# An attention and Fourier layer on one core: x1's columns from a transposed copy of x, scaled and shifted by GpSimd, in place of TensorE's turns

## The chip, the cores and the metric

One core of one Trainium2 chip. The time is that of one execution on the device, in microseconds; of the kernel before the median of three runs is given.

## The reference

The input x has 16384 rows (8 batches of 2048) of 512 float32 numbers. Cut to what matters:

```python
x1 = layernorm(x)
q, k, v = elu(x1 @ Wq.T + bq) + 1, elu(x1 @ Wk.T + bk) + 1, x1 @ Wv.T + bv     # 16 heads of 32
kv = einsum('nshd,nshm->nhmd', k, v)                                            # per batch and head
z = 1 / einsum('nlhd,nhd->nlh', q, k.sum(axis=1) + 1e-6)
hs = (q @ kv * z) @ Wd.T + bd + x1
h = layernorm(hs, 1e-12) * gamma + beta
x2 = x + layernorm(h)
out = x2 + layernorm(real(ifft(fft(layernorm(x2)) @ W)) + bias)
```

The FFT part is one 512x512 matrix (called m), made at the start. Every product is done as a split product: each operand is written as a high part (rounded by ScalarE's copy) and a low part (operand minus high part), and three matmuls replace one.

## The kernel before

The 16384 rows are 128 tiles of 128 rows. Four tiles are a group (32 groups), 16 tiles a batch. `step(t)` is the work of one group: it projects q and k of group t and sums the outer products of k and x1 (`outer_kx`), and it takes group t - 4 (`LAG`) through attention, the two layer norms and the Fourier matrix (`attention`, `transpose_x3`, `ffn`). A batch's sums must be complete before its attention, hence the lag; a step that opens a batch (`boundary`) has the batch's extra work (`copy_kx`, `sum_k`, `kv_blocks`, `kvw_*`, the new denominators).

Each engine has its own list of calls per step, `step_inner` and `step_boundary`, written out in the order in which that engine performs them, and hand-written lists for the first two groups and for the last two. An engine does its list strictly in order; semaphores connect the engines. SP issues all DMAs in one such list.

How x1 is made. `load_xa` brings tile m of x (two buffers). VectorE takes its moments (`stats_1`, line 1039, `moments_1`, line 1045), GpSimd the scale r1 and the shift nm1 (`scales_1`), ScalarE writes x1f (`make_x1f`, line 612, five buffers). From x1f two things are made. First, rows as they are: `x1_high` and `x1_low` (line 379) into x1_hl, the operand of `outer_kx`. Second, columns: `transpose_x1` (TensorE, four transposes of 128x128, line 1897) turns the tile into the PSUM bank `t_ps`; `x1t_hi` (ScalarE) and `x1t_low` (VectorE, line 1051) read that bank into x1_T, the operand of `project_q` (which wants all four tiles of a group) and `project_k` (one tile). Column 511 of x1f is 1 and meets the bias, which stands in the weights' last row.

`t_ps` is one bank. It serves x1's turns, x3's turns (`transpose_x3`, line 2009, read by line 1208) and the spread of the denominators (`spread_z`, line 1975, read by line 1112). `turns_free` waits until the last turn has been read.

The chain of a tile in the second half: `attention` (TensorE), `residual` (VectorE, 1138), `stats_h`, `moments_h`, `scale_h` (GpSimd), `centre_h` (1159) and `affine_h` (1167), `stats_u`, `moments_u`, `scale_u`, `normalise_u` (1174), `add_x` (1192), `stats_x`, `moments_x`, `scales_x`, `make_x3` (ScalarE, 690), `transpose_x3`, `x3t_hi`, `x3t_low` (1208), `ffn` (TensorE), `square_y` (ScalarE), `scale_y` (GpSimd), `finish` (1214), `store`. `attention(n)` waits for `finish` of tile n - 3, since both use bank 6. GpSimd also makes `q_low` (line 386). Lines 1885 to 1887 are the three matmuls of every split product; VectorE's `k_low` is line 1071, and `q_feature` line 1059.

Of the kernel before, what the change touches and what calls it, by code (L numbers as in the profile page):

```python
# [14 lines left out]
LAG = 4  # L15
AHEAD = 4
# [21 lines left out]
def tile_ok(n):  # L38
    return 0 <= n < NT
# [15 lines left out]
def build(nc, x, wq, wk, wv, wd, rows, bd, gamma, beta, wr, wi, fbias, dft, back, consts, spread_f, out):  # L55
    with ExitStack() as ctx:
# [21 lines left out]
        x1f = sb("x1f", [P, 5, D])  # L78
# [11 lines left out]
        z_hi = sb("z_hi", [P, D], F32R)  # L90
# [14 lines left out]
        r1, nm1 = sb("r1", [P, NT]), sb("nm1", [P, 4])  # L105
# [7 lines left out]

        late_xb = [xa[:, 0, :], xa[:, 1, :], xb[:, 0, :], xb[:, 1, :], xb[:, 2, :]]
        kv_T = kx_T[:, 0, :].rearrange("p (c n) -> p c n", c=C)
# [8 lines left out]
        row_bc, m_sb, fb = late[:, 4:7, :], late[:, 4:6, :], late[:, 6, :]  # L124
# [16 lines left out]
        def x2_buf(n):  # L141
            return x2[:, n % 3, :] if n < LATE else x1f[:, (n - LATE) % 5, :]
# [23 lines left out]
        def z_bank(u, s):  # L166
# [10 lines left out]
        xbl_in, outl_st = sems("xbl_in", 5), sems("outl_st", 5)  # L177
        xa_in, xb_in, out_st, wd_in = sems("xa_in", 2), sems("xb_in", 3), sems("out_st", 3), sems("wd_in", 2)
# [13 lines left out]
            sem(n) for n in "h_ok bnh_ok mvh_ok c_ok a_ok bnu_ok mvu_ok u_ok x2_ok bnx_ok mvx_ok x3lo fin_ok".split())  # L192

# [11 lines left out]
        def _(sp):  # L205
            def load_xa(m):
                if tile_ok(m):
                    wait(sp, x1f_ok, m - 1)
                    sp.dma_start(xa[:, m % 2, :], x[m * P:(m + 1) * P, :]).then_inc(xa_in[m % 2], 16)

            def load_xb(n):
                if tile_ok(n):
                    if n < LATE:
                        wait(sp, x2_ok, n - 2)
                    elif n < LATE + 2:

                        sp.wait_ge(x1f_ok, NT)
                    else:

                        sp.wait_ge(*x2_made(n - 5))  # L220
# [26 lines left out]
            sp.dma_start(wr_sb, chunked(wr)).then_inc(wr_in, 16)  # L247
            load_xa(4)
            load_xa(5)
            sp.dma_start(row_bc[:, 2, :], rows[2].partition_broadcast(P)).then_inc(row_in[2], 16)  # L250
            sp.dma_start(w_vT[:], chunked(wv)).then_inc(wv_in, 16)
            load_xa(6)
            load_xa(7)
            sp.dma_start(cosm, chunked(dft[0])).then_inc(cos_in, 16)
            sp.wait_ge(wless, 6)
            sp.dma_start(wi_sb, chunked(wi)).then_inc(wi_in, 16)
            sp.dma_start(sinm, chunked(dft[1])).then_inc(sin_in, 16)
            sp.dma_start(backm, chunked(back)).then_inc(back_in, 16)
            sp.dma_start(spread_sb[:], spread_f).then_inc(spread_in, 16)
            sp.dma_start(bd16[:], bd.partition_broadcast(P)).then_inc(bd_in, 16)  # L260
            sp.dma_start(beta_bc[:], beta.partition_broadcast(P)).then_inc(bc_in, 16)
            load_wd(0, 0)
            load_wd(0, 1)

            def step_inner(t):
                s, m = t - LAG, 4 * t
                n = 4 * s
                load_xa(m + 4)
                load_xa(m + 5)
                load_xa(m + 6)  # L270
                store(n - 4)
                load_xa(m + 7)
                load_xb(n + 1)
                load_xb(n + 2)
                store(n - 3)
                load_xb(n + 3)
                store(n - 2)
                load_xb(n + 4)
                store(n - 1)
# [1995 lines left out]
```

## Time and profile before

| | |
|---|---|
| median of three runs | 2154.87 us (2153.91 to 2158.31) |
| profiled execution | 2154.43 us, its span 2152.6 us |
| TensorE busy | 2067.1 us, 96% |
| VectorE busy | 1602.6 us, 74% |
| ScalarE, GpSimd busy | 993.5 and 993.4 us, 46% each |
| mean granted clock of TensorE | 0.993 |

A busy time counts overlapping instructions once. The rows name engines PE (TensorE), DVE (VectorE), ACT (ScalarE), POOL (GpSimd) and SP; out<-in gives the program's names without buffer numbers, and "x_T" stands for x1_T and x3_T alike; "x4" is a count. In brackets, or behind the bar, stands the time for which the engine was idle just before, and what it waited for.

### The profile page before, as it was taken

Reading aid. Unit: us, or ns where it says so; the run is one execution under the profiler, and the core shown is the slowest. Engines: PE = TensorE matmul, PEld = TensorE weight load, DVE = VectorE, ACT = ScalarE, POOL = GpSimd, SP = SyncE. Lnnn points to the kernel's source line nnn. Section 1 sums busy time; section 2 is a strip of 40 time slices with the busy share of each in tenths; the row PEclk is TensorE's granted clock in tenths of the full one; section 3 lists DMA queues with packets and bytes.
Section 4 is the critical chain, followed back from the end, with each engine's and each line's share of the span. In section 5 each row is a group of like instructions: output and inputs, shape, how many; then the busy total and the mean of one; then the engine's idle time right before and its main releaser. Section 6 shows DMA issues by size and latency. Waiting matters only on the chain.

```text
span 2152.6 us, 28832 instructions
## 1 busy us (share of the span) xinstructions
PE 2067.1 (96%) x9568; PEld 1643.1 (76%) x9568; DVE 1602.6 (74%) x2756; ACT 993.5 (46%) x1773; POOL 993.4 (46%) x1827
## 2 busy tenths in 40 slices
PE   5999999999999999999999999999999999998786
PEld 4877777877778777777787777787787878786564
DVE  6444777778777877778777787778877787777785
ACT  4444444444444544444454444444444445443233
POOL 2122445545444454444555354454544444543576
PEclk9999999999999999999999999999999999999899
DMA  6102111121111111121111211112111111111111
GB/s 211 38 20 60 35 49 45 55 64 55 59 50 55 54 55 55 50 77 42 45 54 51 69 58 45 55 40 69 59 49 60 45 55 59 50 40 50 35 59 59
DMA packets 65569, 120.03 MB, mean 56 GB/s; under 512 B 6928, under 2 KB 8592, under 8 KB 65424
## 3 DMA queue, kind: packets, MB, share of 16 engines
q1 hardware_dynamic: 65424, 118.21, 17.5%
q8 instruction: 78, 1.28, 0.3%
q14 instruction: 67, 0.55, 0.1%
HBM read 84.62 MB, written 33.55 MB: 55 GB/s over the span
## 4 chain that ended last, share of the span: by engine, by line
PE 49%; DVE 25%; POOL 16%; issue 6%; ACT 3%; DMA 0%; ACTq 0%; DVEq 0%; POOLq 0%
PE bank L1885 14%; PE bank L1887 14%; PE bank L1886 14%; POOL q_hl L386 4%; DVE late L1192 2%; DVE bn L1039 2%; DVE late L1167 2%; DVE k_f L1065 2%; DVE x_T L1051 2%; DVE late L1214 2%; POOL r L321 2%; DVE bnu L1180 2%; POOL rsh L321 1%; PE bank L2009 1%; PE bank L1897 1%
## 5 line engine op out<-in xcount | busy, mean ns | idle before, releaser
L379 POOL TENSOR_TENSOR x_hl<-x1f,x_hl 128x512 fp32r<-128x512 f32 x128 | 165.8, 1295 | 207.1 <-ACT x_hl L605 207.1
L386 POOL TENSOR_TENSOR q_hl<-q_T,q_hl 128x512 fp32r<-128x512 f32 x128 | 167.6, 1310 | 165.3 <-ACT q_hl L605 164.4
L1885 PE MATMUL bank<-w_m,x_T 128*128 128x512 f32 x512 | 208.8, 408 | 16.8 <-DVE x_T L1208 16.6
L1885 PE MATMUL bank<-kvw,q_hl 128*128 128x512 f32 x512 | 210.2, 411 | 8.0 <-POOL q_hl L386 4.5
L1885 PE MATMUL bank<-x_T,w_qT 128*128 128x512 f32 x512 | 210.3, 411 | 1.9 <-DVE x_T L1051 1.4
L1885 PE MATMUL bank<-w_kT,x_T 128*128 128x512 f32 x512 | 208.2, 407 | 1.5 <-DVE q_T L1059 1.5
L1885 PE MATMUL bank<-k_hl,x_hl 128*128 128x512 f32 x512 | 206.1, 403 | 1.2 <-DVE k_hl L1071 1.2
L1887 PE MATMUL bank<-w_m,x_T 128*128 128x512 f32 x512 | 204.4, 399 | 0.0
L1886 PE MATMUL bank<-w_m,x_T 128*128 128x512 f32 x512 | 204.2, 399 | 0.0
L1887 PE MATMUL bank<-kvw,q_hl 128*128 128x512 f32 x512 | 203.6, 398 | 0.0
L1886 PE MATMUL bank<-kvw,q_hl 128*128 128x512 f32 x512 | 203.4, 397 | 0.0
L626 ACT ACTIVATE e_q<-bank 128x512 f32<-128x512 f32 x128 | 76.6, 599 | 272.2 <-PE bank L1887 237.7
L1887 PE MATMUL bank<-x_T,w_qT 128*128 128x512 f32 x512 | 201.4, 393 | 0.0
L1886 PE MATMUL bank<-x_T,w_qT 128*128 128x512 f32 x512 | 201.4, 393 | 0.0
L1887 PE MATMUL bank<-w_kT,x_T 128*128 128x512 f32 x512 | 200.7, 392 | 0.0
L1887 PE MATMUL bank<-k_hl,x_hl 128*128 128x512 f32 x512 | 200.5, 392 | 0.0
L1886 PE MATMUL bank<-w_kT,x_T 128*128 128x512 f32 x512 | 199.6, 390 | 0.0
L1886 PE MATMUL bank<-k_hl,x_hl 128*128 128x512 f32 x512 | 199.5, 390 | 0.0
L605 ACT ACTIVATE x_T<-bank 128x512 fp32r<-128x512 f32 x256 | 149.8, 585 | 98.6 <-PE bank L2009 94.0
L605 ACT ACTIVATE k_hl<-k_f 128x512 fp32r<-128x512 f32 x128 | 80.9, 632 | 189.7 <-DVE k_f L1065 189.3
L1167 DVE SCALAR_TENSOR_TENSOR late<-late,rsh,beta_bc 128x512 f32<-128x512 f32 x120 | 91.8, 765 | 85.6 <-POOL rsh L321 84.9
L612 ACT ACTIVATE x1f<-xa,nm,r 128x511 f32<-128x511 f32 x128 | 103.8, 811 | 94.9 <-POOL x_hl L379 47.7
(151 smaller groups left out, 4999.2 us busy)
## 6 DMA issues: line engine op xcount, KB each, us to landing
xa<-x_dram SPq DMA_DIRECT2D x134, 256.0 KB, 2.8
late<-x_dram SPq DMA_DIRECT2D x122, 256.0 KB, 2.6
out_dram<-late SPq DMA_DIRECT2D x114, 256.0 KB, 2.1
w_d<-wd_dram SPq DMA_DIRECT2D x32, 256.0 KB, 2.9
out_dram<-x1f SPq DMA_DIRECT2D x14, 256.0 KB, 2.0
q_T<-wq_dram SPq DMA_DIRECT2D x1, 1024.0 KB, 7.7
kx_T<-wk_dram SPq DMA_DIRECT2D x1, 1024.0 KB, 5.5
late<-wr_dram SPq DMA_DIRECT2D x1, 1024.0 KB, 8.7
```

The costliest lines, as they stand in the source:

```text
L321: return pool.tensor_tensor(rs, ve, mhalf[:], ALU.pow).then_inc(rs_done, 1)
L379: pool.tensor_tensor(x1_hl[:, m % 2, 1, :], x1f[:, m % 5, :], x1_hl[:, m % 2, 0, :], ALU.subtract).then_inc(x1lo_ok, 1)
L386: pool.tensor_tensor(q_hl[:, n % 2, 1, :, :], q_T[:, s % 5, :, i * P:(i + 1) * P], q_hl[:, n % 2, 0, :, :], ALU.subtract).then_inc(qlo_ok, 1)
L605: return act.activation(dst, src, ACT.Copy)
L612: act.activation(x1f[:, m % 5, 0:LAST], xa[:, m % 2, 0:LAST], ACT.Identity, bias=nm1[:, m % 4:m % 4 + 1], scale=r1[:, m:m + 1]).then_inc(x ...
L626: act.activation(e_q[:], mm_ps[m % 2][:], ACT.Relu, scale=-1.0).then_inc(rq_ok, 1)
L1039: dve.bn_stats(bn1[:, j, :], xa[:, j, :]).then_inc(bn1_ok, 1)
L1051: dve.tensor_tensor(x1_T[:, 1, :, i * P:(i + 1) * P], t_ps[:].rearrange("p (c n) -> p c n", c=C), x1_T[:, 0, :, i * P:(i + 1) * P], ALU.su ...
L1167: dve.scalar_tensor_tensor(out=h_buf(n), in0=h_buf(n), scalar=rsh[:, j:j + 1], in1=beta_bc[:], op0=ALU.mult, op1=ALU.add).then_inc(a_ok, 1)
L1885: pe.matmul(dst, left_hi, right_hi, start=start, stop=False, **kw)
L1886: pe.matmul(dst, left_hi, right_lo, start=False, stop=False, **kw)
L1887: return pe.matmul(dst, left_lo, right_hi, start=False, stop=stop, **kw)
```

## The change

The host gives a second input, `xt`, in which each tile of x is transposed: 128 partitions (a column within its chunk) by 4 chunks by 128 rows. For all tiles but the first four (`FIRST`):

- SP loads the transposed tile into `x_T` (two buffers). It stores the tile's scales (one number per partition, r1, and one, nm1) into `scratch` in DRAM and loads them back as two rows of 128 numbers, broadcast to all partitions (`row_rn`).
- GpSimd multiplies `x_T` by the row of scales and adds the row of shifts, in place (`scale_xt`, `shift_xt`).
- `x1t_hi` and `x1t_low` read `x_T` in place of the PSUM bank, in two instructions each: chunks 0 to 2, and 127 partitions of chunk 3. The partition that holds the 1 is set once at the start.
- TensorE has no `transpose_x1`.

Beside this: `make_x1f` no longer reads xa. A further load of x (`load_xc`) brings the tile to `x1f` (three buffers instead of five), where it is normalised in place, later than before (`make_x1f(m + 2)` in step t, where it was m + 4). The moments and scales are made earlier (`stats_1(m + 8)` where it was m + 4). `z_hi` is gone: `z_high` writes z_all, which `z_low` reads and overwrites. `row_bc` moves to another buffer, so that `wi` is loaded without waiting. SP has one `step` for all groups, and the lists of all engines are in a new order. The tail's x2 buffers include `x_T`.

The diff at its core:

```diff
+FIRST = TPG
-        x1f = sb("x1f", [P, 5, D])
+        x1f = sb("x1f", [P, 3, D])
+        x_T = sb("x_T", [P, 2, C, P])
+        row_rn = sb("row_rn", [P, 2, 2, P])
+        scratch = nc.dram_tensor("scratch", [4, 2, P, 1], F32).ap()
...
+            def load_xc(m):
+                if tile_ok(m):
+                    wait(sp, x1lo_ok, m - 2)
+                    if 3 <= m < FIRST + 3:
+                        sp.wait_ge(x1t_ps, m - 2)
+                    sp.dma_start(x1f[:, m % 3, 0:LAST], x[m * P:(m + 1) * P, 0:LAST]).then_inc(xc_in[m % 3], 16)
+            def load_xt(m):
+                if tile_ok(m):
+                    if m >= FIRST + 2:
+                        sp.wait_ge(xtlo, m - 1)
+                    sp.dma_start(x_T[:, m % 2].rearrange("p c n -> p (c n)"), xt[m]).then_inc(xt_in[m % 2], 16)
+            def scales_out(m):
+                if tile_ok(m):
+                    sp.wait_ge(nm1_ok, m + 1)
+                    wait(sp, xt_ok, m - 3 - FIRST)
+                    sp.dma_start(scratch[m % 4, 0], r1[:, m:m + 1]).then_inc(rn_out[m % 2], 16)
+                    sp.dma_start(scratch[m % 4, 1], nm1[:, m % 12:m % 12 + 1]).then_inc(rn_out[m % 2], 16)
+            def scales_in(m):
+                if tile_ok(m):
+                    sp.wait_ge(rn_out[m % 2], 32 * ((m - FIRST) // 2 + 1))
+                    wait(sp, xt_ok, m - 1 - FIRST)
+                    sp.dma_start(row_rn[:, m % 2].rearrange("p a n -> p (a n)"),
+                                 scratch[m % 4].rearrange("a p o -> (a p o)").partition_broadcast(P)).then_inc(rn_in[m % 2], 16)
...
 SP, the start
             load_xa(0)
+            load_xc(0)
             load_xa(1)
+            load_xc(1)
             sp.dma_start(cst[:], consts).then_inc(cst_in, 16)
             sp.dma_start(wq_sb, chunked(wq)).then_inc(wq_in, 16)
             sp.dma_start(row_bc[:, 0, :], rows[0].partition_broadcast(P)).then_inc(row_in[0], 16)
+            load_xc(2)
             load_xa(2)
             load_xa(3)
+            load_xc(3)
             sp.dma_start(wk_sb[:], chunked(wk)).then_inc(wk_in, 16)
...
 SP, one step for all groups
+            def step(t):
+                s, m = t - LAG, 4 * t
+                n, b = 4 * s, s // 4
+                load_xb(n - 1)
+                store(n - 5)
+                if t:
+                    load_xc(m + 2)
+                scales_out(m + 6)
+                load_xa(m + 8)
+                scales_out(m + 7)
+                load_xa(m + 9)
+                scales_in(m + 6)
...
+                load_xb(n)
+                store(n - 4)
...
+                    load_xc(m + 3)
+                load_xt(m + 6)
+                load_xb(n + 1)
+                store(n - 3)
+                load_xt(m + 7)
+                scales_in(m + 7)
+                scales_out(m + 8)
+                load_xa(m + 10)
+                scales_out(m + 9)
+                load_xa(m + 11)
+                load_xc(m + 4)
+                load_xt(m + 8)
+                scales_in(m + 8)
+                load_xb(n + 2)
+                store(n - 2)
+                load_xc(m + 5)
+                load_xt(m + 9)
+                scales_in(m + 9)
...
 GpSimd
+            def scale_xt(m):
+                if tile_ok(m):
+                    pool.wait_ge(xt_in[m % 2], 16 * ((m - FIRST) // 2 + 1))
+                    pool.wait_ge(rn_in[m % 2], 16 * ((m - FIRST) // 2 + 1))
+                    pool.tensor_tensor(x_T[:, m % 2], x_T[:, m % 2], row_rn[:, m % 2, 0:1, :].broadcast_to([P, C, P]),
+                                       ALU.mult).then_inc(xs_ok, 1)
+            def shift_xt(m):
+                if tile_ok(m):
+                    pool.wait_ge(xs_ok, m + 1 - FIRST)
+                    pool.tensor_tensor(x_T[:, m % 2], x_T[:, m % 2], row_rn[:, m % 2, 1:2, :].broadcast_to([P, C, P]),
+                                       ALU.add).then_inc(xt_ok, 1)
...
 GpSimd, second half of step_inner
                 scales_x(n - 1)
+                scale_xt(m + 6)
+                shift_xt(m + 6)
                 x1_low(m + 2)
                 q_low(n + 2)
+                scale_xt(m + 7)
                 scale_h(n)
+                shift_xt(m + 7)
+                scales_1(m + 10)
+                scales_1(m + 11)
+                scale_y(n - 2)
                 scale_u(n)
-                scale_y(n - 2)
                 x1_low(m + 3)
+                scale_xt(m + 8)
                 scales_x(n)
+                shift_xt(m + 8)
                 q_low(n + 3)
                 scale_h(n + 1)
+                scale_xt(m + 9)
                 scale_u(n + 1)
+                shift_xt(m + 9)
                 scale_y(n - 1)
...
 GpSimd, the start
             scales_1(0)
+            x1_low(0)
             scales_1(1)
...
 ScalarE
             def make_x1f(m):
                     act.wait_ge(nm1_ok, m + 1)
-                    wait(act, x1t_ps, m - 4)
-                    wait(act, x1lo_ok, m - 4)
-                    act.activation(x1f[:, m % 5, 0:LAST], xa[:, m % 2, 0:LAST], ACT.Identity, bias=nm1[:, m % 4:m % 4 + 1],
+                    act.wait_ge(xc_in[m % 3], 16 * (m // 3 + 1))
+                    act.activation(x1f[:, m % 3, 0:LAST], x1f[:, m % 3, 0:LAST], ACT.Identity, bias=nm1[:, m % 12:m % 12 + 1],
                                    scale=r1[:, m:m + 1]).then_inc(x1f_ok, 1)
             def x1t_hi(m):
+                    if m < FIRST:
+                        act.wait_ge(x1t_ps, m + 1)
+                        copy(x1_T[:, 0, :, o], t_ps[:].rearrange("p (c n) -> p c n", c=C)).then_inc(xthi, 1)
+                        return
+                    act.wait_ge(xt_ok, m + 1 - FIRST)
+                    act.wait_ge(k_ps, m - 3)
+                    copy(x1_T[:, 0, 0:C - 1, o], x_T[:, m % 2, 0:C - 1]).then_inc(xth3, 1)
+                    act.wait_ge(xth3, m + 1 - FIRST)
+                    copy(x1_T[0:P - 1, 0, C - 1, o], x_T[0:P - 1, m % 2, C - 1]).then_inc(xthi, 1)
...
 VectorE
+                    dve.tensor_tensor(x1_T[:, 1, 0:C - 1, o], x_T[:, m % 2, 0:C - 1], x1_T[:, 0, 0:C - 1, o],
+                                      ALU.subtract).then_inc(xtl3, 1)
+                    dve.wait_ge(xtl3, m + 1 - FIRST)
+                    dve.tensor_tensor(x1_T[0:P - 1, 1, C - 1, o], x_T[0:P - 1, m % 2, C - 1], x1_T[0:P - 1, 0, C - 1, o],
+                                      ALU.subtract).then_inc(xtlo, 1)
...
 VectorE, part of step_inner
                 moments_h(n)
                 centre_h(n)
+                stats_1(m + 10)
+                moments_1(m + 10)
+                stats_1(m + 11)
+                k_feature(m + 2)
                 affine_h(n)
...
 VectorE, the start
             less_last(0)
+            less_last(1)
             stats_1(2)
-            less_last(1)
...
 TensorE, step (the same four times)
-                if more:
-                    if boundary(s):
-                        pe.wait_ge(qp_ok, 4 * s + 3)
-                    turns_free(m + 4, n - 2)
-                    transpose_x1(m + 4)
                 project_k(m + 1)
```

## Rows read from the trace of the kernel before

**Rows 1.** The page, busy time by engine, and TensorE by slices.
```profile
PE 2067.1 (96%) x9568; PEld 1643.1 (76%) x9568; DVE 1602.6 (74%) x2756; ACT 993.5 (46%) x1773; POOL 993.4 (46%) x1827
...
PE   5999999999999999999999999999999999998786
```

**Rows 2.** The page, the chain that ended last, by engine.
```profile
PE 49%; DVE 25%; POOL 16%; issue 6%; ACT 3%; DMA 0%; ACTq 0%; DVEq 0%; POOLq 0%
```

**Rows 3.** Windows by stage: length; PE, PEld, DVE, ACT, POOL busy; clock; DMA share; GB/s.
```profile
0.00:110.00 110.00, 88.23 (x389) 72.18 (x390) 60.95 (x102) 49.71 (x79) 25.51 (x51) 1.00 0.38 122
110.00:1898.00 1788.00, 1770.42 (x8278) 1411.40 (x8277) 1351.19 (x2333) 855.08 (x1530) 826.23 (x1518) 1.00 0.17 53
1898.00:2152.60 254.60, 208.40 (x904) 159.54 (x903) 190.43 (x322) 88.76 (x164) 141.69 (x259) 0.94 0.15 49
```

**Rows 4.** Windows of a group that opens a batch and of an inner one.
```profile
1194.70:1264.60 69.90, 69.58 (x337) 55.12 (x339) 56.38 (x95) 32.81 (x60) 30.64 (x56) 1.00 0.19 61
1264.60:1326.10 61.50, 60.68 (x283) 48.69 (x276) 47.04 (x83) 29.31 (x53) 30.54 (x56) 1.00 0.17 52
```

**Rows 5.** Timeline of TensorE around one x1 turn: start, length, instruction.
```profile
1179.54 0.60 PE L1897 MATMUL bank<-cst,x1f 128*128 128x128 f32 x4
1179.89 0.47 PE L1885 MATMUL bank<-k_hl,x_hl 128*128 128x512 f32 x1
1180.21 0.39 PE L1886 MATMUL bank<-k_hl,x_hl 128*128 128x512 f32 x1
1180.43 0.39 PE L1887 MATMUL bank<-k_hl,x_hl 128*128 128x512 f32 x1
```

**Rows 6.** Waits of TensorE from 110 to 1898 us: total, times, longest.
```profile
PE bank L2009 <- DVE x_T L1051: 5.6, 19, 0.5
PE bank L1885 <- DVE late L1214: 2.4, 6, 0.4
...
PE bank L1885 <- POOL q_hl L386: 1.9, 6, 0.3
PE bank L1897 <- DVE q_T L1112: 1.5, 1, 1.5
...
PE bank L1897 <- DVE x_T L1051: 0.5, 1, 0.5
```

**Rows 7.** Groups by line, whole run.
```profile
L379 POOL TENSOR_TENSOR x_hl<-x1f,x_hl 128x512 fp32r<-128x512 f32 x128 | 165.8, 1295 | 207.1 <-ACT x_hl L605 207.1
...
L1051 DVE TENSOR_TENSOR x_T<-bank,x_T 128x512 fp32r<-128x512 f32 x128 | 87.8, 686 | 68.8 <-ACT x_T L605 68.3
...
L1045 DVE BATCH_NORM_AGGREGATE mv<-bn 128x2 f32<-128x6 f32 x128 | 22.7, 177 | 1.6
```

**Rows 8.** DMA issues: instruction, count, KB each, us to landing.
```profile
xa<-x_dram SPq DMA_DIRECT2D x134, 256.0 KB, 2.8
...
out_dram<-late SPq DMA_DIRECT2D x114, 256.0 KB, 2.1
```

**Rows 9.** Timeline of TensorE and VectorE around one finish.
```profile
1194.68 0.39 PE L1885 MATMUL bank<-x_T,w_qT 128*128 128x512 f32 x1
...
1200.13 0.39 PE L1885 MATMUL bank<-kvw,q_hl 128*128 128x512 f32 x1
...
1197.67 0.73 DVE L1214 SCALAR_TENSOR_TENSOR late<-bank,rsy,late 128x512 f32<-128x512 f32 x1
```

**Rows 10.** Timeline of GpSimd and VectorE, two meetings.
```profile
1245.78 1.28 POOL L386 TENSOR_TENSOR q_hl<-q_T,q_hl 128x512 fp32r<-128x512 f32 x1 [2.01 <-ACT q_hl L605]
...
1245.82 1.80 DVE L1192 TENSOR_TENSOR late<-late 128x512 f32<-128x512 f32 x1
...
1253.93 1.29 POOL L379 TENSOR_TENSOR x_hl<-x1f,x_hl 128x512 fp32r<-128x512 f32 x1 [0.49 <-ACT x_hl L605]
...
1254.14 1.63 DVE L1071 TENSOR_TENSOR k_hl<-k_f,k_hl 128x512 fp32r<-128x512 f32 x1
```

**Rows 11.** Timeline of TensorE, its first projection.
```profile
24.99 0.80 PE L1885 MATMUL bank<-x_T,w_qT 128*128 128x512 f32 x1 [1.41 <-DVE x_T L1051]
```

More of the change, by code:

```diff
@@ L112, in build @@
         ssq, vey, rsy = sb("ssq", [P, 2]), sb("vey", [P, 2]), sb("rsy", [P, 2])
+        late_x2 = [x1f[:, 0, :], x1f[:, 1, :], x1f[:, 2, :]] + [x_T[:, i].rearrange("p c n -> p (c n)") for i in range(2)]
         late_xb = [xa[:, 0, :], xa[:, 1, :], xb[:, 0, :], xb[:, 1, :], xb[:, 2, :]]
+        scratch = nc.dram_tensor("scratch", [4, 2, P, 1], F32).ap()
         kv_T = kx_T[:, 0, :].rearrange("p (c n) -> p c n", c=C)
@@ L141, in x2_buf @@
         def x2_buf(n):
-            return x2[:, n % 3, :] if n < LATE else x1f[:, (n - LATE) % 5, :]
+            return x2[:, n % 3, :] if n < LATE else late_x2[(n - LATE) % 5]
         def xb_buf(n):
@@ L461, in _ @@
             scales_1(4)
-            x1_low(0)
             scales_1(5)
-            x1_low(1)
+            scale_xt(4)
             scales_1(6)
+            shift_xt(4)
+            scale_xt(5)
+            shift_xt(5)
             scales_1(7)
@@ L469, in _ @@
             scales_1(8)
-            x1_low(4)
             scales_1(9)
-            x1_low(5)
+            scale_xt(6)
+            shift_xt(6)
+            scale_xt(7)
+            shift_xt(7)
             scales_1(10)
             scales_1(11)
+            x1_low(4)
+            scale_xt(8)
+            shift_xt(8)
+            scale_xt(9)
+            shift_xt(9)
+            x1_low(5)
+            scales_1(12)
+            scales_1(13)
+            scale_xt(10)
+            shift_xt(10)
             x1_low(6)
+            scale_xt(11)
+            shift_xt(11)
             x1_low(7)
+            scales_1(14)
+            scales_1(15)
+            scale_xt(12)
+            shift_xt(12)
+            scale_xt(13)
+            shift_xt(13)
             for t in range(2, NG):
@@ L616, in x1t_hi @@
                 if tile_ok(m):
[L617 to L620 removed]
+                    o = slice(m % TPG * P, (m % TPG + 1) * P)
+                    if m < FIRST:
[7 more added lines that the diff above has]
+                    copy(x1_T[0:P - 1, 0, C - 1, o], x_T[0:P - 1, m % 2, C - 1]).then_inc(xthi, 1)
             def relu_q(m):
@@ L873, in _ @@
             x1t_hi(5)
-            make_x1f(7)
             relu_k(2)
-            x1t_hi(6)
             exp_k(2)
@@ L901, in _ @@
             exp_k(4)
+            x1t_hi(8)
+            make_x1f(7)
             k_high(4)
             odd_left(3)
-            x1t_hi(8)
             relu_k(5)
             exp_k(5)
+            x1t_hi(9)
             odd_matrix(0)
@@ L1585, in _ @@
             left_even(2)
+            fb_stats()
             left_odd(2)
-            stats_1(11)
-            moments_1(11)
+            fb_moments()
+            fb_centre()
+            stats_1(12)
             q_feature(7)
+            moments_1(12)
+            stats_1(13)
+            moments_1(13)
             k_feature(4)
+            x1t_low(8)
             k_low(4)
```

806 lines of the change are left out of this document (385 added, 421 removed).

## The prediction

> **What bounds the kernel now.** I read the page first: TensorE is busy 96% of the span and its row in the slices is full from the second slice to the last four; VectorE stands at 74%, ScalarE and GpSimd at 46% [rows 1]. The chain that ended last names other engines too, TensorE 49%, VectorE 25%, GpSimd 16% [rows 2], so some hand-overs between them arrive just in time. The windows by stage settle what that means [rows 3]: from 110 to 1898 us TensorE is idle for 1788.0 - 1770.4 = 17.6 us in all; the start (0 to 110) holds 21.8 us of its idle time and the tail (after 1898) 46.2. So in the middle, 28 groups or so, a microsecond of TensorE work removed is a microsecond of time gained, as long as nothing else becomes late. By groups [rows 4], one that opens a batch takes 69.9 us with VectorE busy 56.4 (81%), an inner one 61.5 us with VectorE busy 47.0 (76%) and GpSimd 30.5 (50%).
>
> **What goes.** 124 of 128 turns of x1 leave TensorE (four transposes each). A duration in the list doesn't give their price, since matmuls overlap; starts do. In [rows 5] the four start at 1179.54 and the next matmul at 1179.89, 0.35 us; that matmul is followed after 0.32, where 0.22 is usual: 0.10 more. So a turn costs 0.45 us, and 124 x 0.45 = 55.8 us. With the turns goes their use of the PSUM bank `t_ps`, which x3's turns and `spread_z` share: TensorE waited 5.6 us, in 19 places, to turn x3 until VectorE had read the x1 turn out (L1051), 1.5 us ahead of an x1 turn for L1112, and 0.5 ahead of one for L1051 [rows 6]. These are the waits of the middle; those of the start stay, as the first group is still turned. Sum 5.6 + 1.5 + 0.5 = 7.6 us. TensorE's own bound is 2152.6 - 55.8 - 7.6 = 2089.2 us of span.
>
> **What is added, off TensorE.** GpSimd gets two 128x512 operations per tile (scale, shift). Their kind with a stride-0 operand isn't in the trace; the nearest is its subtraction of the same size, 1295 ns [rows 7]. Bounds: 1.3 us, and twice that if the broadcast operand were read slower. At 1.3, 248 x 1.3 = 322 us; an inner group goes from 30.5 to 40.9 us of GpSimd in one that shrinks to about 59.5, 69%. At 2.6 it would be 51.3 of 59.5, 86%, still short of the bound. ScalarE's copy and VectorE's subtraction (686 ns) become two each, over three chunks and one. The columns are the same, so only the fixed part of an instruction is new; a whole VectorE instruction on six elements takes 177 ns (L1045), so below 0.2 us each [rows 7]: at most 0.8 us per group on either engine, and 25 us over the run that TensorE doesn't see. `make_x1f` works in place, `z_high` writes where `z_low` reads: nothing. The reordering of moments eight tiles ahead of use costs no instruction.
>
> VectorE does not become the bound by work alone: in an inner group 47.0 + 0.8 of 59.5 us (80%), in the first of a batch 57.2 of about 68 (84%).
>
> **The transfers.** Two more loads of 256 KB per tile (`x1f`, `x_T`), two stores of one column (128 packets of 4 bytes) and a broadcast of 1 KB to each partition. The middle runs at a DMA share of 0.17 [rows 3]; two more 256 KB loads beside the four transfers per tile of today make it about 0.26, plus small packets. An x load lands 2.8 us and a store 2.1 us after issue [rows 8], so scale to row takes about 2.1 + 2.8 = 5 us plus the queue, and `scales_out(m + 8)` stands a whole group (some 60 us) ahead of `x1t_hi(m + 8)`. The tighter loop is `x_T`, which has two buffers: x1t_low(m + 4), load 2.8, two GpSimd operations 2.6, then ScalarE for m + 6. That is 5.4 us plus queueing, while `x1t_hi(m + 6)` must wait for `project_k(m + 2)`, four blocks of 2.7 us (two blocks of 12 matmuls run from 1194.68 to 1200.13 [rows 9]) after project_k(m + 1). Hidden: 0. Its cover is worth several microseconds; if it is gone, the next late thing is `project_q(0, t + 1)`, which wants all four tiles.
>
> **The contention.** GpSimd's big operations and VectorE's with two SBUF operands exclude one another in this trace. L1192, in a shape that takes 0.69 us elsewhere (L1051 in [rows 7]), took 1.80 when it began 0.04 us after GpSimd's 1.28 us subtraction; L1071 took 1.63, begun 0.21 after one [rows 10]. A hit is 1.1 us at most on VectorE. The Trainium skill (SBUF — State Buffer, "Who interferes with whom") says the same of a VectorE instruction with two SBUF inputs: the one that starts first holds the shared port for its whole length. By that rule the moved `x1t_low`, which now reads SBUF twice where it read PSUM, joins the excluded kind; the trace of before can't show that for this instruction.
>
> How often does it happen? Per inner group there are 8 big GpSimd operations now and 16 such VectorE instructions (k_low, centre, affine, add for four tiles). After: 16 and 24. The two hits shown return once in every four groups (L1192's six times from 482 to 1755 us). TensorE's waits that answer to them, for L1214 and for L386, are 2.4 and 1.9 us in the middle [rows 6]: 4.3 us. Scaled by 16/8 x 24/16 = 3 that is 12.9 us, 8.6 more. The path that feels it has little room: the block of ffn ends at 1194.68, its finish on VectorE ends at 1197.67 + 0.73 = 1198.40, and the attention block that needs it starts at 1200.13 [rows 9]: 1.7 us of slack, and up to two turns (0.9) that padded such a gap are gone. So I take 12 us more, not 8.6. Lower end 0 (every operation placed in a hole); upper end: each of 248 new operations hits for 1.1 us, 273 us on VectorE, which with 1351 busy + 25 would still be 1649 of about 1725 us in the middle, so it reaches TensorE through missing slack only.
>
> **Start and tail.** Before, TensorE's first projection starts at 24.99 [rows 11]. Now two more tiles stand ahead of `cst` and `wq`, `x1_low(0)` (1.3 us) stands ahead of `scales_1(1)` on GpSimd, which `load_xa(3)` waits for and `wk` is behind, and `less_last(1)` (2.4 us on VectorE) is ahead of `stats_1(2)`: about 2.5 us later. Then tiles 4 to 7 must come through the scratch before `project_q(0, 1)` near 64 us, with SP's queue waiting on each pair of scales: 1 to 2 us. I take +4 (0 to +10). The tail has no x1 turn either way and its hand-written orders move little: 0 (from -5 to +5).
>
> **Sum.** 2152.6 - 55.8 - 7.6 + 4 + 12 = 2105.2 us of span. The profiled execution took 2154.43 around a span of 2152.6, so +1.8: 2107.0; it lies 0.4 under the median of the three runs (2154.87). Forecast 2107, 2.2% faster; alone, this case runs from 2097 to 2125.
>
> **Rivals.**
> - Everything hidden: GpSimd and VectorE never meet at a place where TensorE feels it. For it: today only 2 of 32 big operations in four groups hit hard. Against: twice the operations. 2107 - 12 = 2095, and down to 2088 if the start loses nothing.
> - Slower through the port: the finish chain. If a scale or shift sits ahead of `scale_y` (1.3 us) and the following VectorE instruction is hit (1.1), finish is 2.4 us late against 1.7 or 0.8 us of slack: TensorE loses 0.7 to 1.6, mean 1.15 us, in that tile. The 59.4 us of net gain (55.8 + 7.6 - 4) over 120 tiles are 0.5 us per tile, so it decides when more than 43% of the tiles are hit. Two in three: 92 us, 2095 + 92 = 2187. For it: VectorE at 84% in the boundary groups and in-order queues; against: big operations meet seldom today, and the new order puts `stats_1` and `k_feature` (no second SBUF operand) between centre and affine, beside `scale_xt`. The Trainium skill's rule named above speaks for this rival.
> - The rows or `x_T` come late, since SP's queue is in order and each pair of scales now waits in it ahead of x loads and stores: 1.5 us at project_q in each of 30 groups is 45 us on top of 2095, 2140; even with a sum above the forecast it is slower only from 2 us per group on.
> - Gain and loss cancel within 0.2% (4.3 us, about what a measurement here can tell from no change).
>
> **Chances.** Forecast 0.45; all hidden 0.25; late rows 0.10; cancelling 0.04; port, slower 0.16. Faster is the sum of the first three, 0.80; same 0.04; slower 0.16. The range from 2088 to 2160 leaves out the slower rival and little else.
>
> **What would show it.** Right: L1897 down to 16 matmuls, TensorE's busy time near 2011, no wait of L2009 for L1051, inner groups of about 59.5 us, scale and shift near 1.3 us, VectorE's two-SBUF instructions with more rows of 1.6 to 1.8 us, first projection at 27 to 28. Wrong: TensorE waits in the middle well above 30 us; if they name L1208 or L1214, the port or GpSimd's queue did it; if they name the x1_T subtraction behind a DMA wait, the transfers did; scale or shift above 2 us would break the sum at its least known term.

## The result: 17.9% slower, and the profile after

The changed kernel takes 2539.49 us (median of four runs, 2526.53 to 2551.31), the kernel before beside it 2154.39 (four runs): ratio 1.1785, 95% interval 1.1763 to 1.1808. The forecast was 2107, 2.2% faster, and its range ended at 2160; the slowest rival was 2187. It was wrong in sign, and no rival came near. The profiled execution is the 2526.53 us one, its span 2524.7.

The page of the changed kernel: busy time, slices of TensorE, its clock and the DMA, the queue's packets with their MB and share, the chain that ended last by engine and by line [rows 1, 2].
```profile
PE 2131.6 (84%) x9072; PEld 1660.0 (66%) x9072; DVE 1745.5 (69%) x2880; ACT 1025.1 (41%) x1897; POOL 1345.4 (53%) x2077
...
PE   4877879888889888889888888888889888899786
...
PEclk9998999899899999999989999899999989999899
DMA  5554434343445344453443444454345343421111
...
q1 hardware_dynamic: 155280, 200.62, 40.5%
...
DVE 26%; DMA 25%; PE 18%; POOL 17%; issue 7%; SPq 5%; ACT 2%; POOLq 0%; ACTq 0%; DVEq 0%
DMA xa<-x_dram 20%; PE bank L2011 5%; PE bank L2013 5%; PE bank L2012 5%; DMA x1f<-x_dram 3%; DVE late L1283 3%; DVE k_f L1182 2%; DVE late L1308 2%; DVE x_T L1165 2%; POOL rsu L369 2%; POOL q_hl L449 2%; DVE bnu L1296 2%; DVE late L1290 2%; DVE k_hl L1188 2%; SPq L239 2%
```
TensorE has 496 instructions less and is busy 64.5 us longer; no engine is full. DMA, which had 0% of the chain, has 25%, 20% of it the loads of `xa`. The windows by stage of the changed kernel [rows 3]:
```profile
0.00:110.00 110.00, 67.13 (x249) 53.12 (x250) 48.21 (x79) 36.03 (x57) 41.68 (x63) 0.91 0.60 162
110.00:2270.00 2160.00, 1856.01 (x7912) 1448.22 (x7911) 1503.95 (x2479) 896.74 (x1673) 1162.70 (x1753) 0.93 0.43 79
2270.00:2524.70 254.70, 208.46 (x914) 158.62 (x912) 193.33 (x324) 92.35 (x168) 141.03 (x261) 0.95 0.16 51
```
The tail is the old one. The middle has 304 us of idle TensorE where it had 17.6, and its DMA share is 0.43 where the forecast had 0.26. The waits of the changed kernel (total, times, longest) and its DMA issues (KB each, us to landing) [rows 6, 8]:
```profile
DVE bn L1149 <- DMA xa<-x_dram: 376.5, 99, 11.3
POOL ve L367 <- DVE mv L1155: 345.9, 96, 12.7
...
ACT x1f L717 <- DMA x1f<-x_dram: 254.3, 43, 11.5
...
PE bank L2011 <- DVE late L1330: 159.6, 33, 9.3
```
```profile
xa<-x_dram SPq DMA_DIRECT2D x134, 256.0 KB, 10.8
x1f<-x_dram SPq DMA_DIRECT2D x128, 255.5 KB, 3.5
x_T<-xt_dram SPq DMA_DIRECT2D x124, 256.0 KB, 2.7
```
`xa` lands 10.8 us after issue where it took 2.8; `x_T`, issued elsewhere in the same queue, still takes 2.7. What differs is what stands ahead of it: the two column stores per tile. The timeline of SP, VectorE and TensorE in the changed kernel (start, length, instruction, idle before):
```profile
1199.73 0.42 SPq L217 DMA_DIRECT2D xa<-x_dram  x1
1200.26 0.38 SPq L238 DMA_DIRECT2D scratch<-r  x1
1200.67 0.43 SPq L239 DMA_DIRECT2D scratch<-nm  x1
1201.15 0.43 SPq L217 DMA_DIRECT2D xa<-x_dram  x1
...
1201.65 0.68 DVE L1182 SCALAR_TENSOR_TENSOR k_f<-bank,k_f 128x512 f32<-128x512 f32 x1
1209.75 0.69 DVE L1149 BATCH_NORM_STATS2 bn<-xa 128x6 f32<-128x512 f32 x1 [7.43 <-DMA xa<-x_dram]
...
1211.75 0.74 DVE L1283 SCALAR_TENSOR_TENSOR late<-late,rsh,beta_bc 128x512 f32<-128x512 f32 x1
...
1213.10 0.73 DVE L1330 SCALAR_TENSOR_TENSOR late<-bank,rsy,late 128x512 f32<-128x512 f32 x1
...
1213.98 0.77 PE L2011 MATMUL bank<-kvw,q_hl 128*128 128x512 f32 x1 [4.77 <-DVE late L1330]
1214.54 0.63 PE L2012 MATMUL bank<-kvw,q_hl 128*128 128x512 f32 x1
1214.96 0.63 PE L2013 MATMUL bank<-kvw,q_hl 128*128 128x512 f32 x1
```
This is one place of many, and it shows the path of the loss. The x load of 1199.73, issued between two pairs of column stores, lands some 10 us later; `stats_1` (L1149) waits 7.43 us for it; VectorE works in order, so the affine (L1283) and the finish (L1330) of other tiles, which don't need that x, stand behind it; TensorE has no bank to write to and waits 4.77 us. Then its matmuls start 0.42 us apart where [rows 5] have 0.22. The windows of the wait and of what follows it give the clock (the number behind the busy times):
```profile
1209.20:1213.98 4.78, 0.01 (x2) 0.04 (x1) 4.20 (x9) 1.10 (x2) 1.01 (x3) 0.95 0.44 121
1213.98:1217.50 3.52, 3.52 (x9) 2.84 (x10) 2.16 (x5) 2.59 (x6) 3.04 (x4) 0.58 0.78 254
```
The granted clock of 0.58 is near the lower level, 1.2 of 2.4 GHz, after 4.78 us with next to no matmul. Over the run the mean clock is 0.932 where it was 0.993, so TensorE's busy time grew although its work shrank.

A second cost stands in the groups by line of the changed kernel [rows 7]: GpSimd's two new operations, then VectorE's instructions on SBUF.
```profile
L430 POOL TENSOR_TENSOR x_T<-x_T,row_rn 128x512 f32<-128x512 f32 x124 | 176.5, 1424 | 76.4 <-DMA row_rn<-scratch 49.4 <-DMA x_T<-xt_dram 26.8
...
L436 POOL TENSOR_TENSOR x_T<-x_T,row_rn 128x512 f32<-128x512 f32 x124 | 164.5, 1327 | 4.5
L1275 DVE SCALAR_TENSOR_TENSOR late<-late,mvh,gamma_bc 128x512 f32<-128x512 f32 x120 | 113.9, 949 | 3.8
L1283 DVE SCALAR_TENSOR_TENSOR late<-late,rsh,beta_bc 128x512 f32<-128x512 f32 x120 | 113.1, 942 | 48.1 <-POOL rsh L369 48.0
...
L1290 DVE TENSOR_SCALAR late<-late,mvu,rsu 128x512 f32<-128x512 f32 x114 | 99.2, 870 | 45.6 <-POOL rsu L369 45.1
L1308 DVE TENSOR_TENSOR late<-late 128x512 f32<-128x512 f32 x114 | 96.6, 847 | 1.7
...
L1165 DVE TENSOR_TENSOR x_T<-x_T 128x384 fp32r<-128x384 f32 x124 | 83.7, 675 | 3.1 <-ACT x_T L711 2.9
...
L1168 DVE TENSOR_TENSOR x_T<-x_T 127x128 fp32r<-127x128 f32 x124 | 51.8, 418 | 4.3
```
The affine mean was 765 ns before, the normalise (L1290) 551; the two halves of `x1t_low` take 1093 ns together where one instruction took 686.

### The profile page after: what moved, and what is told of

It is laid out like the page before. It is cut to its first block, busy times and chain, and to the rows that moved or that the text cites. A ratio compares the mean times of both kernels' runs of the same rounds, so it can differ in the third digit from the quotient of the medians.

```text
span 2524.7 us, 29238 instructions
## 1 busy us (share of the span) xinstructions
PE 2131.6 (84%) x9072; PEld 1660.0 (66%) x9072; DVE 1745.5 (69%) x2880; ACT 1025.1 (41%) x1897; POOL 1345.4 (53%) x2077
## 4 chain that ended last, share of the span: by engine, by line
DVE 26%; DMA 25%; PE 18%; POOL 17%; issue 7%; SPq 5%; ACT 2%; POOLq 0%; ACTq 0%; DVEq 0%
DMA xa<-x_dram 20%; PE bank L2011 5%; PE bank L2013 5%; PE bank L2012 5%; DMA x1f<-x_dram 3%; DVE late L1283 3%; DVE k_f L1182 2%; DVE late L1308 2%; DVE x_T L1165 2%; POOL rsu L369 2%; POOL q_hl L449 2%; DVE bnu L1296 2%; DVE late L1290 2%; DVE k_hl L1188 2%; SPq L239 2%
## 5 line engine op out<-in xcount | busy, mean ns | idle before, releaser
L2011 PE MATMUL bank<-kvw,q_hl 128*128 128x512 f32 x512 | 229.6, 448 | 171.4 <-DVE late L1330 159.6
L1149 DVE BATCH_NORM_STATS2 bn<-xa 128x6 f32<-128x512 f32 x128 | 88.2, 689 | 376.8 <-DMA xa<-x_dram 376.5
L2011 PEld LDWEIGHTS bank<-kvw,q_hl 128*128 128x128 f32 x512 | 108.4, 212 | 216.2 <-issue 177.8
L2011 PE MATMUL bank<-w_m,x_T 128*128 128x512 f32 x512 | 213.4, 417 | 40.1 <-DVE x_T L1324 39.7
L2011 PE MATMUL bank<-k_hl,x_hl 128*128 128x512 f32 x512 | 208.8, 408 | 33.3 <-DVE k_hl L1188 33.3
L2011 PE MATMUL bank<-x_T,w_qT 128*128 128x512 f32 x512 | 221.7, 433 | 13.5 <-DVE x_T L1168 11.3
L2012 PE MATMUL bank<-kvw,q_hl 128*128 128x512 f32 x512 | 222.6, 435 | 0.0
L2013 PE MATMUL bank<-kvw,q_hl 128*128 128x512 f32 x512 | 221.4, 432 | 0.0
L367 POOL TENSOR_SCALAR ve<-mv 128x1 f32<-128x1 f32 x128 | 32.8, 256 | 348.6 <-DVE mv L1155 345.9
L430 POOL TENSOR_TENSOR x_T<-x_T,row_rn 128x512 f32<-128x512 f32 x124 | 176.5, 1424 | 76.4 <-DMA row_rn<-scratch 49.4
L2012 PE MATMUL bank<-x_T,w_qT 128*128 128x512 f32 x512 | 211.7, 413 | 0.0
L2013 PE MATMUL bank<-x_T,w_qT 128*128 128x512 f32 x512 | 211.5, 413 | 0.0
L717 ACT ACTIVATE x1f<-x1f,nm,r 128x511 f32<-128x511 f32 x128 | 103.2, 806 | 259.6 <-DMA x1f<-x_dram 254.3
L2011 PE MATMUL bank<-w_kT,x_T 128*128 128x512 f32 x512 | 204.9, 400 | 0.0
L2012 PE MATMUL bank<-k_hl,x_hl 128*128 128x512 f32 x512 | 203.4, 397 | 0.0
L2013 PE MATMUL bank<-k_hl,x_hl 128*128 128x512 f32 x512 | 203.4, 397 | 0.0
L449 POOL TENSOR_TENSOR q_hl<-q_T,q_hl 128x512 fp32r<-128x512 f32 x128 | 182.7, 1434 | 33.3 <-ACT q_hl L711 33.3
L2013 PE MATMUL bank<-w_kT,x_T 128*128 128x512 f32 x512 | 200.3, 391 | 0.0
## 6 DMA issues: line engine op xcount, KB each, us to landing
xa<-x_dram SPq DMA_DIRECT2D x134, 256.0 KB, 10.8
```

Of the source, the lines that this page charges most:

```text
L430: pool.tensor_tensor(x_T[:, m % 2], x_T[:, m % 2], row_rn[:, m % 2, 0:1, :].broadcast_to([P, C, P]), ALU.mult).then_inc(xs_ok, 1)
L449: pool.tensor_tensor(q_hl[:, n % 2, 1, :, :], q_T[:, s % 5, :, i * P:(i + 1) * P], q_hl[:, n % 2, 0, :, :], ALU.subtract).then_inc(qlo_ok, 1)
L717: act.activation(x1f[:, m % 3, 0:LAST], x1f[:, m % 3, 0:LAST], ACT.Identity, bias=nm1[:, m % 12:m % 12 + 1], scale=r1[:, m:m + 1]).then_in ...
L1149: dve.bn_stats(bn1[:, j, :], xa[:, j, :]).then_inc(bn1_ok, 1)
L2011: pe.matmul(dst, left_hi, right_hi, start=start, stop=False, **kw)
L2012: pe.matmul(dst, left_hi, right_lo, start=False, stop=False, **kw)
```

## The experiments

Each is one run; the kernel before took 2151.2 to 2155.83 us beside them, so differences of a few us say nothing. Times are given as measured, with the span (1.8 less) in brackets.

**The changed kernel taken apart.** First, each store as one packet:
```diff
-sp.dma_start(scratch[m % 4, 0], r1[:, m:m + 1])
+sp.dma_start(scratch[m % 4, 0].rearrange("p o -> o p"), cst[0:1, 0:P])
```
(nm1's store alike, with another row.)

> The changed kernel, but each of the two stores of scales per tile writes one packet of 512 bytes (a row of a constant) instead of 128 packets of 4 bytes; the columns of x1 are therefore scaled by wrong numbers. All waits, loads and GpSimd operations stay. Theory Q (the 256 small packets per tile keep the DMA rings busy, and the x load issued right behind them lands late, 10.8 us where it was 2.8): the x load lands in about 3 us again, VectorE's wait for it falls from 376 us to under 30, and the span falls from 2525 to between 2095 and 2200. Rival P (GpSimd's added work, through the shared port and GpSimd's queue, is the cost): the span stays above 2450. Rival S (SP's own order, with more issues and waits in one queue, is the cost): above 2400.

2263.9 us (2262.0), above the 2200 at which the expectation ended. xa lands 3.1 us after issue, and VectorE waits 33.4 us for it in the whole run, not 376.5. The stores are worth 263 us; 110 of loss remain.

Then scale and shift on one column (`x_T[:, m % 2, 0, 0:1]`) instead of 512, once with the stores as they are, once with one packet each:

> The changed kernel, but GpSimd's scale and shift touch one column of x_T each instead of 512, with the same waits and signals; the rest of x1's columns stays unscaled x. Theory Q: the x load still lands about 10.8 us after issue and VectorE still waits some 370 us for it; the span falls by no more than 80 us, from 2525 to 2445 or above, for the port's part (four kinds of VectorE instruction are together some 90 us longer than before). Rival P: the span falls below 2250.

2566.1 (2564.3): no gain at all. VectorE waits 469.6 us for xa here (376.5 in the changed kernel): what GpSimd gives back goes into waits for transfers. Judged by this run alone, GpSimd's work would be free.

> The changed kernel with both suspects away: one packet per store of scales (of constants), and GpSimd's scale and shift on one column only, so x1's columns are wrong. If the small packets (theory Q) and the port with GpSimd's queue (theory P) are together the whole excess, the time is between 2080 and 2120, the prediction's bound for TensorE alone plus the start. If something third costs (SP's order, the split copies, the later make_x1f), it stays above 2150.

2168.1 (2166.3), so a third cost is left. Beside one-packet stores GpSimd's two operations cost 2262.0 - 2166.3 = 95.7 us. With the scale left and the shift taken out:

> The changed kernel with one packet per store (of constants) and with the scale but without the shift (one column of it only): half of GpSimd's added work; x1's columns are wrong. Between 2264 (both) and 2168 (neither). If the port's cost goes by the number of meetings: 2205 to 2230. If GpSimd's load only hurts above a threshold: below 2190.

2217.6 (2215.8): 49.5 for the scale, 46.2 for the shift, or 0.4 us for each of 124 operations of 1.3 to 1.5 us. The second costs about what the first does; these three points show no threshold.

**The same pieces beside the kernel before.** Two column stores ahead of each x load, which nobody reads:
```diff
+if m >= 6:
+    sp.dma_start(scratch[m - 2, 0], r1[:, m - 2:m - 1]).then_inc(col_out, 16)
+    sp.dma_start(scratch[m - 2, 1], r1[:, m - 2:m - 1]).then_inc(col_out, 16)
 sp.dma_start(xa[:, m % 2, :], ...)
```


> The kernel before with one thing added: ahead of each load of x for the moments, SP stores two columns of one number per partition to DRAM (256 packets of 4 bytes per tile), which nobody reads. Theory Q: x loads behind them land some 8 us later than the 2.8 us of before, VectorE waits for them, and the time rises from 2154 by 50 us at least, to 2200 to 2500. Rivals P and S: the stores cost SP 2 x 0.43 us per tile and nothing else; the time stays within 10 us of 2154.

2690.65 (2688.8), also above the expected range: 244 stores of half a KB make the old kernel 25% slower. Its queue and DMA issues:
```profile
q1 hardware_dynamic: 100560, 118.35, 30.8%
...
xa<-x_dram SPq DMA_DIRECT2D x134, 256.0 KB, 11.9
...
scratch<-r SPq DMA_DIRECT2D x244, 0.5 KB, 9.4
```
And two GpSimd operations of 128x512 per tile of 12 to 127:

> The kernel before with GpSimd's added work alone: two operations of 128x512 per tile for tiles 12 to 127, on constants, with a stride-0 second operand, at the places in GpSimd's list that the changed kernel has them; z_hi is dropped as in the change, for room. The columns of x1 still come from TensorE. Theory Q: GpSimd's operations take 1.3 to 1.45 us each, VectorE's two-SBUF instructions get longer by 50 to 100 us in all, and the time rises by 10 to 60 us, to 2165 to 2215. Rival P: it rises by 250 us or more.

2299.8 (2298.0), +148 us, between the two expectations; TensorE waits 62.8 us for `x3t_low` and 39.7 for the finish.

**Why the stores are slow.** Four runs change the stores of the 2690 us run, beside the kernel before: where they go, their size, their spacing, their queue. To a column in SBUF:

> The kernel before with the same added stores as in the run that took 2691 us (256 packets of 4 bytes per tile ahead of each load of x), but into SBUF (a column of another tile) instead of DRAM. If the slow part is the small write to DRAM: within 20 us of 2154, loads of x land in about 3 us. If any 4-byte packet is slow, wherever it goes: above 2500.

2158.63 (2156.8). 64 bytes per partition, to DRAM:

> The kernel before with two stores of 128 packets of 64 bytes per tile to DRAM at the same places. If the cost goes by the packet as long as it is small: about 2691 again, above 2500. If it goes with 4 bytes alone (less than some unit of the memory): within 60 us of 2154.

2154.37 (2152.5). 4 bytes, each number 64 bytes from the next in DRAM (`scratch[m - 2, 0, :, 0:1]` of `[NT, 2, P, 16]`):

> The kernel before, with the two column stores of the earlier run (128 packets of 4 bytes each, to DRAM, ahead of each x load of tiles 6 on), but with every packet at an address of its own in DRAM, 64 bytes from the next. If writes to neighbouring addresses are what is slow, this is near 2155 us, x lands in 3 us and the scratch in under 3. If the size of a packet of 4 bytes going to DRAM is what is slow, it is near 2690 us again and x lands in about 12 us.

2157.9 (2156.1), with the packets and bytes of the 2690 us run:
```profile
q1 hardware_dynamic: 100560, 118.35, 19.2%
...
xa<-x_dram SPq DMA_DIRECT2D x134, 256.0 KB, 3.0
...
scratch<-r SPq DMA_DIRECT2D x244, 0.5 KB, 1.7
```
So neither the count of packets nor their size alone is the cause. Packets of 64 bytes side by side are quick, and so are packets of 4 bytes 64 bytes apart; 4-byte writes to neighbouring addresses of DRAM are slow. The Trainium skill (DMA: Bandwidth & Descriptors, "Specifications") asks for transfers of at least 512 bytes at full rate and says that below this the DMA engine reads, modifies and writes. By size alone all three kinds of stores to DRAM should suffer alike; here only the 4-byte ones side by side do. Last, the neighbouring 4-byte stores issued on ScalarE's own queue, behind `make_x1f` and so at another moment than before:

> The kernel before, with the two column stores of 4-byte packets per tile (tiles 4 to 125) issued by ScalarE on its own DMA queue, behind make_x1f, and SP's queue as before. If the packets hold up what is behind them in their own queue, x lands in about 3 us and the time is near 2155 to 2165. If they hold up the DMA engines for every queue, x lands late again (over 6 us) and the time is 2300 us or more.

2412.61 (2410.8). Its two queues and their issues:
```profile
q1 hardware_dynamic: 65424, 118.21, 29.8%
q10 hardware_dynamic: 35136, 0.14, 0.8%
...
xa<-x_dram SPq DMA_DIRECT2D x134, 256.0 KB, 9.8
...
scratch<-r ACTq DMA_DIRECT2D x244, 0.5 KB, 8.1
```
q1 now holds just the packets of the kernel before, where its share was 17.5%. That is 0.298 x 16 x 2410.8 / 65424 = 0.176 us per packet against 0.175 x 16 x 2152.6 / 65424 = 0.092: the mean packet of SP's own queue takes nearly twice as long. Queue and moment together take 278 of the 536 us away, and 258 stay. The Trainium skill (the same page, "Queues, rings and completion order") says that a DMA engine takes turns between its queues packet by packet; the late x here shows that such turns, if they are taken, don't shield one queue from the other's slow writes.

Back in the changed kernel, the stores spread by 64 bytes:

> The changed kernel, with each number of the two column stores 64 bytes from the next in DRAM in place of 4. The row load has the same size and place but reads 1 KB of a constant, since the spread-out numbers are no row (x1's columns are scaled by wrong numbers). If the neighbouring addresses are what held up the queue, the time is that of the run with one packet per store, 2264 us (2255 to 2285), and xa lands in 3 us. If in the changed kernel something else holds it up, it is above 2400 us.

2270.52 (2268.7), xa 3.5 us: 256 of the 263 us are the neighbouring addresses. The row load reads a constant here, so no run shows what it costs to read a row back from numbers 64 bytes apart.

**Repairs.** r1 and nm1 side by side, one store of 128 packets of 8 bytes per tile:

> The changed kernel with r1 and nm1 side by side, so that one store of 128 packets of 8 bytes replaces two stores of 128 packets of 4; same values, same bytes, half the packets. Theory Q with the cost by the packet: the x load lands some 4 us earlier (10.8 to about 7) and about half of the 263 us between the changed kernel and the one with one packet goes: 2350 to 2430. If the cost goes by the bytes or is fixed per tile, nothing changes: above 2480.

2282.95 (2281.2), xa 5.7. Half the packets leave 19 of the 263 us, not half of them as expected: xa lands 2.6 us later than with one packet and VectorE waits 97.1 us for it, not 33.4, but little of that reaches the end of the run. Both x loads ahead of the pair of stores:

> The changed kernel with SP's order changed in four places per group: both loads of x for the moments are issued ahead of the pair of stores of scales, not between and behind them; everything else as it is. Theory Q1 (the loss is the x load's place behind the small packets): the load lands in 3 to 4 us, VectorE's wait for it goes, and the time falls to 2264 or near it, at most 2320. Theory Q2 (the packets hold the rings whoever stands behind them; other loads inherit the delay): the load lands early, but the x1f, x_T and x loads behind the stores land 8 us later instead, and the time stays above 2400.

2350.6 (2348.8), xa 4.3: VectorE's wait for xa falls from 376.5 to 81.4 us, but ScalarE's for x1f, whose load still stands behind the stores, only from 254.3 to 190.0. The scales of two tiles turned by VectorE (a 32x32 transpose) and stored as 16 packets of 128 bytes, with both x loads first:

> The changed kernel repaired: VectorE turns the scales of two tiles in a 32x32 transpose, so that SP stores them as 16 packets of 128 bytes instead of 512 of 4; the loads of x for the moments stand ahead of them. Two small VectorE instructions per pair of tiles are added. Theory Q: the x load lands in about 3 us, and the time comes to what one packet per store gave, 2264, within 30 us; slower than the kernel before by the port's part (P, some 150 us).

2325.05 (2323.2), xa 4.0, 61 us above the one-packet version where 30 at most were expected. VectorE has 125 instructions more, and TensorE waits 106.7 us for its `x3t_low` where it waited 78.8. The 8-byte version, with both x loads first and `x3t_low` earlier in VectorE's list:

> The version with stores of 8 bytes (2283 us), with both loads of x for the moments ahead of the stores, and with x3t_low moved ahead of the VectorE instructions beside it in inner groups (stats_x, stats_h, k_low), since TensorE waited 71 us for it. Expected: the wait for x3t_low falls by half or more, the loads land in 3 to 4 us, 2210 to 2260; still slower than the kernel before.

2282.74 (2280.9): the wait for `x3t_low` falls from 71.1 to 50.6 us and that for the finish rises from 52.5 to 74.1; 2210 to 2260 had been expected. None beats the kernel before.

**The gain side.** The kernel before, turns taken out, nothing put in; `x1t_hi` and `x1t_low` read x1f as it stands:
```diff
 def transpose_x1(m):
+    if m >= TPG:
+        return
```


> The kernel before in its own order, with x1's turns taken off TensorE for tiles 4 on, and nothing put in their place: x1_T is read from x1f as it stands, so the columns of x1 are the wrong way round. If the prediction's 55.8 us of turns and 7.6 us of waits are right, the span is about 2089 us and no more than 5 beside it. If TensorE is held by other engines as soon as its work shrinks, it lies between 2110 and 2150 us.

2131.08 (2129.2). TensorE's waits from 110 to 1876 us, and `x1t_low`, of this kernel:
```profile
PE bank L1890 <- DVE x_T L1213: 17.2, 20, 0.9
...
PE bank L1890 <- DVE late L1219: 5.1, 12, 0.5
```
```profile
L1056 DVE TENSOR_TENSOR x_T<-x1f,x_T 128x512 fp32r<-128x512 f32 x124 | 106.1, 856 | 48.4 <-ACT x_T L605 47.7
```
It gains 23.4 us of span where 63.4 were forecast. TensorE's busy time fell from 2067.1 to 2019.6, 47.5 us or 0.38 per turn; its idle time rose from 85.5 to 109.6. Its waits for `x3t_low` in the middle went from 0.3 to 17.2, and the mean `x1t_low`, which now reads SBUF twice, from 686 to 856 ns. That mean hides two kinds. The median is 687 ns, as before; 25 of the 124 take 1.2 to 1.6 us, and each of these, and no other, began while GpSimd was in an operation of 128x512. In the kernel before, reading PSUM, 25 also began so, and none took over 0.70 us. How much of the missing 40 us is due to these 21 us of VectorE, and how much to the missing turns alone, no run separates. With the two GpSimd operations as well:

> The kernel before in its own order, with x1's turns off TensorE for tiles 4 on (x1_T read from x1f unturned, so x1's columns are the wrong way round), and with the two GpSimd operations of 128x512 per tile of the earlier run (tiles 12 on; nobody reads them). If GpSimd's work costs what it cost beside the turns, 145 us, it is 2089 + 145 = 2234 us. If TensorE, 63 us shorter, waits for the same late engines, it ends nearly where it did with the turns, 2270 to 2300 us. The prediction's 12 us would give about 2101.

2322.36 (2320.6), 22.6 slower than with the turns and above every expectation. `x1t_low` takes 959 ns in the mean where it took 685 beside the turns, and TensorE's waits for `x3t_low` rise from 62.8 to 99.3 us and for the finish from 39.7 to 69.0: with VectorE held up like this, less work for TensorE no longer helps. And the 2168 us version with `x1t_hi` and `x1t_low` as one instruction each:

> The run with one packet per store and GpSimd's scale and shift on one column, with x1t_hi and x1t_low as one instruction each again (the partition of ones is overwritten, so the bias is wrong). The prediction put the split at no loss of time: then 2168 us again, within 3. If VectorE's longer queue makes the finish chain late, some of the 37 us between this run and the kernel before without its turns (2131) comes back: 2145 to 2160 us.

2129.6 (2127.8), as good as the kernel without turns and better than the 2145 to 2160 expected. The groups of the two lines of `x1t_low` in the split version, then the one line of this version:
```profile
L1165 DVE TENSOR_TENSOR x_T<-x_T 128x384 fp32r<-128x384 f32 x124 | 75.7, 611 | 1.2 <-ACT x_T L711 1.0
...
L1168 DVE TENSOR_TENSOR x_T<-x_T 127x128 fp32r<-127x128 f32 x124 | 43.1, 348 | 4.3
```
```profile
L1163 DVE TENSOR_TENSOR x_T<-x_T 128x512 fp32r<-128x512 f32 x124 | 92.3, 744 | 0.8 <-ACT x_T L711 0.8
```
The split adds 611 + 348 - 744 = 215 ns per tile on VectorE and costs 38.5 us. ScalarE's split goes in the same run, so VectorE's share isn't separate, but what grows is a wait for VectorE: TensorE's wait for `x3t_low` from 110 to 1876 us is 38.3 us with it, 13.9 without.

## Why the prediction was wrong

The way from before to after, by spans: 2152.6, turns out 2129.2 (-23.4); new orders, loads, start and one-packet stores, unsplit, 2127.8 (-1.4, no more than single runs differ by); the split 2166.3 (+38.5); the scale 2215.8 (+49.5); the shift 2262.0 (+46.2); the stores' neighbouring packets 2524.7 (+262.7). The prices hold in this order: with the slow stores in place, taking GpSimd's work out gave nothing (2564.3).

- **"The transfers ... Hidden: 0"**: the step that failed, 263 us. It counted "128 packets of 4 bytes" and went on by bytes and share. It followed the loop of the rows and of `x_T`, for which GpSimd waited 49.4 and 26.8 us in all, and did not ask what stands behind the stores in SP's queue: `load_xa`, 0.5 us later, for which VectorE waits in order. "Rows come late" was a rival, at 2140, through the rows and not through x. No row of before has a 4-byte store to DRAM, so its price was unknown, and still it got no upper bound. The DMA share was low too, 0.26 against 0.43, but not by much for the loads: it is 0.29 in the middle of the one-packet version. (The forecast counted four transfers of 256 KB per tile today; the issues list three.)
- **The sign to look for.** The prediction said that waits naming the finish mean the port or GpSimd's queue. TensorE's longest wait in the changed kernel does name it (L1330, 159.6 us), and the cause is a late transfer, one step further back: the timeline shows VectorE itself waiting for xa. Follow a wait past the engine that it names.
- **The contention, 12 us**: measured 95.7 in the changed kernel, 145.4 in the old order. The mechanism is there, the size was off eightfold. GpSimd's two operations lengthen VectorE's busy time from 1678.5 to 1778.8 us between the versions with and without them; how much of the cost came that way and how much through GpSimd's own longer list isn't separated. The frequency was scaled from two waits of TensorE, as if lateness grew in proportion; but the slack of 0.8 to 1.7 us that the step itself had read [rows 9] is used up, and from there each microsecond counts. Its rival put this at 2187: the closest of the cases, and still below 2262. It left out the normalise, with one SBUF operand: 551 ns before, 870 after, where 39 of 114 take 1.5 us, each begun with or during a GpSimd operation of 128x512. The Trainium skill (SBUF — State Buffer, "Who interferes with whom") counts such tensor_scalar instructions, in their two-port modes, among those that exclude GpSimd; the long ones agree, though no row shows the mode.
- **The gain, 63.4 us**: 55.8 was 47.5 by busy time, 0.38 per turn and not 0.45, and the idle time, which should have fallen by 7.6, rose by 24.1: 23.4 were left. "A microsecond of TensorE work removed is a microsecond of time gained" held only as far as VectorE's slack went, which the turns had padded; the text had seen that padding (0.9 us) and charged it to the contention alone. It had also seen that `x1t_low` would join the excluded kind, and gave that no price beside the turns.
- **The split, "TensorE doesn't see" it**: 38.5 us. The size per group was right (215 ns x 4 = 0.86 us against 0.8); that it was hidden was not. A VectorE that is 80% busy has no slack where the other 20% lie elsewhere.
- **Right**: scale and shift at 1.42 and 1.33 us against 1.3; first projection at 27.98 us against 27 to 28; the tail (46.2 us idle before and after); no visible cost of the new order. At the start TensorE is idle for 30.6 us of the first 110 in the unsplit version against 21.8, so +4 was nearer +9, within its range of 0 to +10; the -1.4 of that version includes it. TensorE's busy time, forecast near 2011, is 2016.8 there and 2131.6 in the changed kernel.

## What to carry to other kernels

Don't write a column of numbers to neighbouring DRAM addresses in packets of 4 bytes beside loads that matter. Numbers 64 bytes apart, pairs of 8 bytes, or a row turned on the chip and stored in packets of 128 bytes were all quicker here, each with a price of its own. And price a transfer by its write pattern and by what stands behind it in the queue and who waits there in order. Before counting a gain on a full engine, read how much slack the next engine has at each hand-over: here 63 us of forecast gain gave 23. Undo costs one at a time from the changed kernel as well as adding them to the old one: with the slow stores in place, GpSimd's 96 us could not be seen.

## What was not expected of the hardware

Stores of 128 packets of 4 bytes to neighbouring DRAM addresses land after 9.4 us, with 64 bytes between them after 1.7, in one column of SBUF after 1.8, and 128 packets of 64 bytes after 1.6; 128 packets of 8 bytes side by side take 4.9. With the slow stores on another queue, the mean packet of SP's queue took 0.176 us, not 0.092. Why neighbouring writes are slow isn't shown by any run here. The same subtraction of VectorE, with its source in SBUF and not in PSUM, had a median of 687 ns against 690, so reading SBUF twice cost nothing by itself here. All 25 that began during a GpSimd operation of 128x512 took 1.2 to 1.6 us; of those that read PSUM, the 25 that began so took no longer than the rest, nor did 48 in the run that adds GpSimd's two operations to the kernel before.
